# A decoder layer on eight cores: relu, product and copy of each feed-forward chunk at other stages of the dequantization

## The chip, the cores and the metric

The kernel runs on the eight cores of one Trainium2 chip. Each core computes 128 of the 1024 token rows and sends nothing to the others. The metric is the device time in microseconds of the slowest core; lower is better. PE, DVE, ACT, POOL and SP in the profile are TensorE, VectorE, ScalarE, GpSimd and SyncE.

## The reference, cut to what matters

A decoder layer: causal self-attention, a cross step against a fake-quantized context, and a feed-forward part, each followed by an addition and a layer norm. The change lies in the feed-forward part. Its weights come as 4-bit codes with a scale for each block of 64, and each of the three products has a low-rank addition:

```python
Wg = (NF4[g_codes] * g_absmax).T        # Wu and Wd alike
y1 = x1 @ Wg + x1 @ g_lora_a @ g_lora_b
y2 = x1 @ Wu + x1 @ u_lora_a @ u_lora_b
x3 = relu(y1) * y2
y3 = x3 @ Wd + x3 @ d_lora_a @ d_lora_b  # 1024 -> 2752 -> 1024
```

## The kernel before, in words

**Tiles.** The feed-forward weights are cut into 66 tiles of 128 x 1024. The hidden width, padded to 2816, is cut into chunks 0 to 5: five of 512 columns and one of 256. A full chunk has four tiles of gate weights and four of up weights, chunk 5 two of each, and 22 tiles f0 to f21 hold the down weights.

**Making a tile.** Each core makes every tile from its codes. The values of the 4-bit table are built as a bent line plus three terms. ScalarE writes the bent line into a ring of 20 tile buffers (`bend`, L167) and then three terms, one after the other, into one of two PSUM buffers (`term`, L183). VectorE adds each term to the tile (`step`, L199). GpSimd multiplies the finished tile by its scales (`scale`, L225) and only then may TensorE read it. The very last tile is scaled by VectorE itself (`scale_last`, L218). Two tiles make a duo, worked on together in three stages, one for each term. A stage of ScalarE is two terms, and with them, in the second and the third stage of a duo, a bend for the next duo. A stage of VectorE is two steps. So a duo costs ScalarE eight and VectorE six instructions of 128 x 1024.

**What is made when.** Tile making begins at the start of the program and runs beside attention and the cross step. When the feed-forward stage begins, 16 duos are done: f0 to f15 have gone to HBM (`spill`) and come back later into ten buffers (`late`), and chunks 0 and 1 lie in the ring. Seventeen duos are left, here called duos 0 to 16, with stages 0 to 50. Duos 0 to 3 make chunk 2, duos 4 to 7 chunk 3, duos 8 and 9 the gate tiles of chunk 4, duos 10 and 11 its up tiles, duo 12 the gate tiles of chunk 5, duo 13 its up tiles, and duos 14 to 16 make f16 to f21.

**What is done with a chunk c.** TensorE multiplies x by the gate tiles (`gate_up(c, 0)`) and the up tiles (`gate_up(c, 1)`, both L1003); the low-rank additions (`low_rank`, L1017) stand between the two. ScalarE takes the relu of the gate result (`relu`, L1089, called relu(c) here). VectorE multiplies it by the up result (`hidden`, L1124). TensorE transposes that product (`turn_h`, L1032), ScalarE copies it into `hT` (`copy_h`, L1095, called copy(c)), and TensorE multiplies it by the down tiles (`down`, L1041).

**What sets the order.** All of it is written out by hand. TensorE's order for a chunk c from 2 on is:

```python
gate_up(c, 0)
turn_h(c - 1)
down(range(per * (c - 2), per * (c - 1)))   # four tiles
gate_up(c, 1)                               # low_rank(c) ahead of it
```

After the last chunk follow `down` of f16, `turn_h(5)`, `down` of f17, the low-rank product of the hidden values (`low_rank_down`, L1048), `down` of f18 and f19, and for each half of the output the last two down tiles and a low-rank matmul (L1078). ScalarE and VectorE go through their stages in order. Three lists of stage numbers (L938 to L940) say after which stage of their own the chunk's work stands in their instruction stream: `gate_ready` for relu on ScalarE, `ready` for hidden on VectorE, `turned` for copy on ScalarE. The waits of these three are:

```python
act.wait_ge(gate_done, c + 1)        # relu(c): first half of low_rank(c)
wait(act, h_turned_done, c - 1)
dve.wait_ge(relu_done, c + 1)        # hidden(c): and all tiles of chunk c used
dve.wait_ge(deq.weight_used, (first_tile + [first_down])[c + 1])
act.wait_ge(h_turned_done, c + 1)    # copy(c): turn_h(c)
```

On TensorE, `gate_up(c + 1, 0)` waits for relu(c), `low_rank(c)` for copy(c - 1), `turn_h(c)` for hidden(c), and every tile for its multiply. SP loads the codes of the duo after next once ScalarE has read the ones that lie in the buffer.

Of the kernel before, what the change touches and what calls it, by code (L numbers as in the profile page):

```python
# [54 lines left out]
EARLY = A_DUOS + B_DUOS + X_DUOS  # L55
# [17 lines left out]
STEPS = len(TERMS)  # L73
# [801 lines left out]
def ffn_phase(nc, deq, ln2, x1, ident, gu_lora_a, gu_lora_b, d_lora_a, d_lora_b, out):  # L875
# [5 lines left out]
    with ExitStack() as ctx:  # L881
# [53 lines left out]

        gate_ready = [EARLY * STEPS + n for n in (4, 11, 20, 29, 38, 45)]  # L938
        ready = [EARLY * STEPS + n for n in (7, 14, 22, 31, 40, 47)]
        turned = [EARLY * STEPS + n for n in (8, 17, 25, 35, 42, 49)]  # L940
        LAST = DUOS * STEPS


# [206 lines left out]
def program(nc, xT, xqT, x, w_qkv, w_o, mask_dram, ctx_dram, rope_k, rope_q, s1, z1, s2, z2, codes, scales,  # L1150
            gu_lora_a, gu_lora_b, d_lora_a, d_lora_b, out):
    with ExitStack() as ctx:
        sb = lambda n, s, d=F32: ctx.enter_context(nc.sbuf_tensor(n, s, d))
        spill = nc.dram_tensor("spill", (SPILL, P, W), F32, kind="Internal").ap()
        deq = Dequantizer(ctx, nc, codes, scales, spill)
        ident = sb("ident", [P, P])
        ident_b = sb("ident_b", [P, P], BF16)
        x1 = sb("x1", [P, D])
        ln2 = Norm(ctx, nc, "ln2")
        with ExitStack() as front:  # L1160
            fsb = lambda n, s, d=F32: front.enter_context(nc.sbuf_tensor(n, s, d))
            qT = fsb("qT", [P, PAIRS, T])
            kT = fsb("kT", [P, PAIRS, S])
            v = fsb("v", [P, ST, D])
            q_first = fsb("q_first", [P, PAIRS, T])
            head_mask = fsb("head_mask", [P, 2])
            mask, qc = fsb("mask", [P, S]), fsb("qc", [P, 16])
            mask_landed, scales_landed = (front.enter_context(nc.semaphore(n)) for n in ("mask_landed", "scales_landed"))
            projection_phase(nc, deq, ident, ident_b, x1, qT, q_first, head_mask, kT, v, mask, mask_landed, qc, scales_landed,
                             xT, xqT, w_qkv, rope_k, rope_q, mask_dram, (s1, z1, s2, z2))  # L1170
            ctx_q, col_term = fsb("ctx_q", [P, KT, D], BF16), fsb("col_term", [P, D])
            with nc.psum_tensor("o_acc", [P, 2, BANK], F32) as o_acc:
                attention_phase(nc, deq, ident, ident_b, qT, q_first, kT, v, x1, o_acc, ctx_q, col_term, mask, mask_landed, qc,
                                scales_landed, x, w_o, ctx_dram)
                cross_phase(nc, deq, ln2, x1, o_acc, ctx_q, col_term, qc, ident_b)
        ffn_phase(nc, deq, ln2, x1, ident, gu_lora_a, gu_lora_b, d_lora_a, d_lora_b, out)
# [100 lines left out]
```

## Time and profile before

| what | value |
|---|---|
| time, median of 3 runs | 434.22 us (433.8 to 446.55) |
| the profiled execution, its own time | 438.0 us |
| its span on the slowest core, core 0 | 435.8 us |
| spans of the other seven cores | 425.2 to 430.2 us |
| granted TensorE clock, mean of core 0 | 0.932 |
| busy share: TensorE, VectorE, ScalarE, GpSimd | 80%, 74%, 68%, 42% |
| feed-forward stage on core 0 | from about 265 us to the end |

The span runs from the first to the last instruction of a core; the execution's own time is 2.2 us longer. A row of a timeline merges neighbouring instructions of one kind: start, time from the first one's start to the last one's end, engine, line, operation, output and inputs, shape, count, and in brackets how long the engine stood idle before it and what released it. Records of two neighbours overlap a little, so the pace of an engine is read from start to start. A matrix product in float32 gives two records for each matmul of the program.

### The profile page before, as it was taken

The page shows a single profiled execution, that of the slowest core. Times are in us where ns is not written, and L with a number is a line of the kernel's source. Part 1 is how long each engine was busy: PE and PEld are TensorE (multiplying, and loading weights), DVE is VectorE, ACT ScalarE, POOL GpSimd, SP SyncE. Part 2 cuts the span into 40 slices and gives each one's busy share as a digit, 9 for nine tenths or more (in the row PEclk, how much of TensorE's full clock was granted, in tenths as well). Part 3 has the DMA queues.
Part 4 walks back from the last instruction along what each step waited for, and adds up shares of the span by engine and source line. Part 5 has one row for each costly group of instructions (what it writes and reads, how often), then busy time and mean ns, then how long its engine had stood idle before and what let it go on. Part 6 is the DMA issues. An engine that isn't in the chain of part 4 may idle for free. (4 is left out here: it accounts for less than half of the span.)

```text
span 435.8 us, 3739 instructions; the slowest of 8 cores (425.2 to 435.8 us)
## 1 busy us (share of the span) xinstructions
PE 347.2 (80%) x1088; PEld 174.0 (40%) x1094; DVE 323.5 (74%) x387; ACT 294.3 (68%) x348; POOL 184.0 (42%) x106
## 2 busy tenths in 40 slices
PE   1999499979999847878678355959999979779493
PEld 0345454664444314544443123424444434245161
DVE  0448758898666759799992479887888789788844
ACT  1556347765878738487891143999899999999910
POOL 1032216323444438556850044445654565456520
PEclk9999699989999997899989866988999999999798
DMA  8999995798665589347474335769647465352001
GB/s 240 307 338 290 293 303 194 208 265 289 226 193 185 180 211 341 125 145 234 145 244 168 116 153 136 282 253 362 233 146 298 144 208 185 105 195 96 0 2 48
DMA packets 26644, 88.07 MB, mean 202 GB/s; under 512 B 3712, under 2 KB 4864, under 8 KB 26560
## 3 DMA queue, kind: packets, MB, share of 16 engines
q1 hardware_dynamic: 25472, 83.64, 59.7%
q10 hardware_dynamic: 1152, 4.19, 2.8%
q8 instruction: 9, 0.15, 0.2%
q14 instruction: 11, 0.09, 0.1%
HBM read 76.29 MB, written 8.91 MB: 196 GB/s over the span
## 5 line engine op out<-in xcount | busy, mean ns | idle before, releaser
L225 POOL TENSOR_TENSOR ring<-ring,scale_rows 128x1024 f32<-128x1024 f32 x65 | 153.0, 2375 | 202.2 <-DVE ring L199 141.5
L199 DVE SCALAR_TENSOR_TENSOR ring<-terms,ring 128x1024 f32<-128x1024 f32 x132 | 158.2, 1221 | 44.8 <-ACT terms L183 44.3
L183 ACT ACTIVATE terms<-code 128x1024 f32<-128x1024 int32 x132 | 134.3, 1020 | 33.4 <-DVE ring L199 31.0
L199 DVE SCALAR_TENSOR_TENSOR ring<-terms,code 128x1024 f32<-128x1024 f32 x66 | 78.5, 1216 | 21.1 <-ACT terms L183 20.8
L1003 PE MATMUL gu<-ring,x2T 128*128 128x512 f32 (+1 forms) x192 | 82.1, 582 | 5.7 <-ACT h L1089 2.9
L167 ACT ACTIVATE ring<-code 128x1024 f32<-128x1024 int32 x66 | 68.9, 1043 | 16.9 <-DMA code<-in_codes 16.9
L183 ACT ACTIVATE terms<-ring 128x1024 f32<-128x1024 f32 x66 | 66.3, 1019 | 13.7 <-DVE ring L199 13.4
L393 PE MATMUL qkv_acc<-x_all,w_qkv_slots 128*128 128x512 f32 x128 | 58.5, 619 | 9.9 <-DMA w_qkv_slots<-in_w_qkv 9.9
L1003 PEld LDWEIGHTS gu<-ring,x2T 128*128 128x128 f32 x192 | 37.0, 198 | 49.1 <-issue 42.7
L395 PE MATMUL qkv_acc<-w_qkv_slots,x_all 128*128 128x512 f32 x96 | 41.9, 592 | 0.0
L393 PEld LDWEIGHTS qkv_acc<-x_all,w_qkv_slots 128*128 128x128 f32 x128 | 25.2, 199 | 41.7 <-issue 31.0
L1041 PE MATMUL y_acc<-late,hT 128*128 128x512 f32 x64 | 28.1, 592 | 0.0
L395 PEld LDWEIGHTS qkv_acc<-w_qkv_slots,x_all 128*128 128x128 f32 x96 | 18.2, 190 | 22.5 <-issue 22.5
L643 PE MATMUL out_ps<-col_term,v 128*64 128x128 f32 x128 | 19.3, 310 | 4.1 <-DVE oT L727 4.1
L643 PEld LDWEIGHTS out_ps<-col_term,v 128*64 128x64 f32 x128 | 15.3, 154 | 6.9 <-issue 6.9
L651 PE MATMUL o_acc<-wo_slots,oT 128*128 128x512 f32 x32 | 14.9, 607 | 3.9 <-DMA wo_slots<-in_w_o 3.9
L634 PE MATMUL turned<-ident,x 128*128 128x128 f32 x44 | 7.4, 295 | 13.0 <-ACT col_term L697 11.2
L1041 PEld LDWEIGHTS y_acc<-late,hT 128*128 128x128 f32 x64 | 11.9, 191 | 13.4 <-issue 13.4
L603 POOL TENSOR_SCALAR ctx_raw<-ctx_raw 128x1024 f32<-128x1024 f32 x8 | 8.8, 1101 | 17.5 <-DVE ctx_raw L711 17.5
L691 ACT ACTIVATE x<-o_acc,row_max 128x512 f32<-128x512 f32 x11 | 7.5, 685 | 12.6 <-DVE row_max L732 12.6
L597 POOL TENSOR_SCALAR ctx_raw<-ctx_raw,qc 128x1024 f32<-128x1024 f32 x8 | 9.8, 1236 | 12.5 <-DMA ctx_raw<-in_ctx 12.5
L730 DVE TENSOR_REDUCE row_max<-o_acc 128x1 f32<-128x512 f32 x16 | 10.9, 682 | 4.8 <-remote 3.5
(115 smaller groups left out, 309.9 us busy)
## 6 DMA issues: line engine op xcount, KB each, us to landing
code<-in_codes SPq DMA_DIRECT2D x58, 512.0 KB, 5.4
w_qkv_slots<-in_w_qkv SPq DMA_DIRECT2D x18, 512.0 KB, 8.8
spill<-ring SPq DMA_DIRECT2D x16, 512.0 KB, 7.1
late<-spill SPq DMA_DIRECT2D x16, 512.0 KB, 7.4
scale_rows<-in_scales SPq DMA_DIRECT2D x12, 512.0 KB, 6.4
ctx_raw<-in_ctx SPq DMA_DIRECT2D x8, 512.0 KB, 5.1
wo_slots<-in_w_o SPq DMA_DIRECT2D x8, 512.0 KB, 5.2
code<-in_codes ACTq DMA_DIRECT2D x8, 512.0 KB, 5.9
```

What stands on the lines that cost most here:

```text
L167: self.nc.scalar.activation(self.ring[:, p % RING], self.code[:, p % CODES], ACT.Prelu, scale=slope, bias=offset, alpha=below).then_inc(se ...
L183: self.nc.scalar.activation(self.terms[:, p % 2], source, ACT.Prelu, scale=slope, bias=offset, alpha=below).then_inc(self.term_ready, 1)
L199: self.nc.vector.scalar_tensor_tensor(out=acc, in0=self.terms[:, p % 2], scalar=limit, in1=summand, op0=cut, op1=ALU.add).then_inc(self.st ...
L225: self.nc.gpsimd.tensor_tensor(acc, acc, rows, ALU.mult).then_inc(self.weight_ready, 1)
L393: last = nc.tensor.matmul(bank, rows[:, cols], x_all[:, kt], **flags)
L395: last = nc.tensor.matmul(bank, x_all[:, kt, cols], rows, **flags)
L597: nc.gpsimd.tensor_scalar(t, t, qc[:, 5:6], qc[:, 3:4], ALU.mult, ALU.add).then_inc(ctx_scaled, 1)
L643: last = nc.tensor.matmul(out_ps[rows], v[:, j, h * HD:(h + 1) * HD], probT[:, h % 2, j], start=j == 0, stop=j == ST - 1)
L651: last = nc.tensor.matmul(o_acc[:, n], oT[:, p], wo[:, p % WO, n * BANK:(n + 1) * BANK], start=p == 0, stop=p == PAIRS - 1)
L730: nc.vector.tensor_reduce(row_max[:, i:i + 1], score[:, i % 2], AX_X, ALU.max).then_inc(max_done, 1)
L1003: last = nc.tensor.matmul(to, x2T[:, kt], tile[:, k * wide:(k + 1) * wide], start=kt == 0 and m == 0, stop=kt == KT - 1 and m == 1)
L1041: last = nc.tensor.matmul(y_acc[:, i], hT[:, f], tile[:, i * BANK:(i + 1) * BANK], start=f == 0, stop=False)
```

## The change

Each entry of the three lists is a stage number within the feed-forward stage, one for each chunk. Seventeen of the eighteen entries become smaller, by one to five stages; relu(0) stays after stage 4. Nothing else changes: the same instructions with the same waits, and the streams of TensorE, GpSimd and SP are the same.

```diff
-        gate_ready = [EARLY * STEPS + n for n in (4, 11, 20, 29, 38, 45)]
-        ready = [EARLY * STEPS + n for n in (7, 14, 22, 31, 40, 47)]
-        turned = [EARLY * STEPS + n for n in (8, 17, 25, 35, 42, 49)]
+        gate_ready = [EARLY * STEPS + n for n in (4, 10, 17, 25, 33, 41)]
+        ready = [EARLY * STEPS + n for n in (5, 12, 20, 27, 35, 43)]
+        turned = [EARLY * STEPS + n for n in (7, 15, 22, 30, 40, 46)]
```

Three places in the streams, before and after. In them `terms<-ring` is a duo's first stage on ScalarE and `terms<-code` its second and third; on VectorE `ring<-terms,code` is the first stage and `ring<-terms,ring` the other two.

On ScalarE before, stages 33 to 36, with copy(3) (`hT<-gu`) behind stage 35:

```order
L183 ACTIVATE terms<-ring 128x1024 x2
L183 ACTIVATE terms<-code 128x1024 x2
L167 ACTIVATE ring<-code 128x1024
L183 ACTIVATE terms<-code 128x1024
L167 ACTIVATE ring<-code 128x1024
L183 ACTIVATE terms<-code 128x1024
L1095 ACTIVATE hT<-gu 128x512
L183 ACTIVATE terms<-ring 128x1024 x2
```

On ScalarE now, stages 30 and 31, with copy(3) behind the first stage of duo 10:

```order
L183 ACTIVATE terms<-ring 128x1024 x2
L1095 ACTIVATE hT<-gu 128x512
L183 ACTIVATE terms<-code 128x1024 x2
L167 ACTIVATE ring<-code 128x1024
L183 ACTIVATE terms<-code 128x1024
L167 ACTIVATE ring<-code 128x1024
```

Copy(3) now stands five stages sooner. All terms of stage 31 and later are queued behind it.

On VectorE before, from stage 33 on, with hidden(4) (`h<-h,gu`) in duo 13 behind stage 40:

```order
L199 SCALAR_TENSOR_TENSOR ring<-terms,code 128x1024 x2
L199 SCALAR_TENSOR_TENSOR ring<-terms,ring 128x1024 x4
L199 SCALAR_TENSOR_TENSOR ring<-terms,code 128x1024 x2
L199 SCALAR_TENSOR_TENSOR ring<-terms,ring 128x1024 x4
L199 SCALAR_TENSOR_TENSOR ring<-terms,code 128x1024 x2
L199 SCALAR_TENSOR_TENSOR ring<-terms,ring 128x1024 x2
L1124 TENSOR_TENSOR h<-h,gu 128x512
L199 SCALAR_TENSOR_TENSOR ring<-terms,ring 128x1024 x2
```

On VectorE now, from stage 31 on:

```order
L199 SCALAR_TENSOR_TENSOR ring<-terms,ring 128x1024 x4
L199 SCALAR_TENSOR_TENSOR ring<-terms,code 128x1024 x2
L199 SCALAR_TENSOR_TENSOR ring<-terms,ring 128x1024 x4
L1124 TENSOR_TENSOR h<-h,gu 128x512
L199 SCALAR_TENSOR_TENSOR ring<-terms,code 128x1024 x2
L199 SCALAR_TENSOR_TENSOR ring<-terms,ring 128x1024 x4
```

Hidden(4) now stands right behind the last step of duo 11, the duo that makes the last up tiles of chunk 4, and in front of duo 12.

On ScalarE before, stages 42 to 45, with copy(4) behind stage 42 and relu(5) (`h<-gu,gate_rate`) behind stage 45:

```order
L183 ACTIVATE terms<-ring 128x1024 x2
L1095 ACTIVATE hT<-gu 128x512
L183 ACTIVATE terms<-code 128x1024 x2
L167 ACTIVATE ring<-code 128x1024
L183 ACTIVATE terms<-code 128x1024
L167 ACTIVATE ring<-code 128x1024
L183 ACTIVATE terms<-code 128x1024
L183 ACTIVATE terms<-ring 128x1024 x2
L1089 ACTIVATE h<-gu,gate_rate 128x256
```

On ScalarE now, stages 39 to 42:

```order
L183 ACTIVATE terms<-ring 128x1024 x2
L183 ACTIVATE terms<-code 128x1024 x2
L167 ACTIVATE ring<-code 128x1024
L1095 ACTIVATE hT<-gu 128x512
L183 ACTIVATE terms<-code 128x1024
L167 ACTIVATE ring<-code 128x1024
L183 ACTIVATE terms<-code 128x1024
L1089 ACTIVATE h<-gu,gate_rate 128x256
L183 ACTIVATE terms<-ring 128x1024 x2
```

Copy(4) now stands behind stage 40 and relu(5) one stage after it, behind stage 41; before, three stages lay between the two.

## Rows read from the trace of the kernel before

**Rows 1.** Page, part 4: chain of waits that ended last, shares by line.

```profile
DVE ring L199 9%; ACT terms L183 9%; ACT ring L167 5%; PE y_acc L1041 2%; PE gu L1048 1%; ACT h L1089 1%; ACT hT L1095 1%; DVE ln_rstd L488 1%; PE y_acc L1078 0%; DVE ln_rstd L485 0%; DVE h L1124 0%; DVE ffn_y L494 0%; DVE ln_stats L470 0%; DVE ffn_y L1143 0%; PE gu L1032 0%
```

**Rows 2.** Busy time by stretch: us, busy (instructions) of PE, PEld, DVE, ACT, POOL; clock, DMA.

```profile
265.00:410.00 145.00, 123.92 (x328) 57.42 (x328) 122.46 (x111) 132.40 (x145) 77.09 (x33) 0.95 0.58 199
```

**Rows 3.** Timeline of VectorE, merged: start us, us, operation, [idle before <-releaser].

```profile
279.21 2.46 DVE L199 SCALAR_TENSOR_TENSOR ring<-terms,code 128x1024 f32<-128x1024 f32 x2
...
288.27 2.46 DVE L199 SCALAR_TENSOR_TENSOR ring<-terms,code 128x1024 f32<-128x1024 f32 x2
...
305.79 2.35 DVE L199 SCALAR_TENSOR_TENSOR ring<-terms,code 128x1024 f32<-128x1024 f32 x2 [0.30 <-ACT terms L183]
...
314.75 2.35 DVE L199 SCALAR_TENSOR_TENSOR ring<-terms,code 128x1024 f32<-128x1024 f32 x2
...
332.16 2.36 DVE L199 SCALAR_TENSOR_TENSOR ring<-terms,code 128x1024 f32<-128x1024 f32 x2 [0.30 <-ACT terms L183]
...
340.53 2.46 DVE L199 SCALAR_TENSOR_TENSOR ring<-terms,code 128x1024 f32<-128x1024 f32 x2
...
349.50 2.46 DVE L199 SCALAR_TENSOR_TENSOR ring<-terms,code 128x1024 f32<-128x1024 f32 x2
...
363.70 1.23 DVE L199 SCALAR_TENSOR_TENSOR ring<-terms,ring 128x1024 f32<-128x1024 f32 x1
...
366.73 2.46 DVE L199 SCALAR_TENSOR_TENSOR ring<-terms,code 128x1024 f32<-128x1024 f32 x2
...
409.96 2.35 DVE L199 SCALAR_TENSOR_TENSOR ring<-terms,code 128x1024 f32<-128x1024 f32 x2
...
417.01 2.35 DVE L218 TENSOR_TENSOR ring<-ring,scale_rows 128x1024 f32<-128x1024 f32 x1
```

**Rows 4.** Timeline of ScalarE, merged, about duo 11 and the copy of chunk 4.

```profile
366.90 1.03 ACT L183 ACTIVATE terms<-ring 128x1024 f32<-128x1024 f32 x1 [0.40 <-DVE ring L199]
...
371.13 1.01 ACT L183 ACTIVATE terms<-code 128x1024 f32<-128x1024 int32 x1
...
393.76 0.58 ACT L1095 ACTIVATE hT<-gu 128x512 f32<-128x512 f32 x1
```

**Rows 5.** Timeline of GpSimd, merged: multiplies of duos 10 and 12.

```profile
365.00 4.69 POOL L225 TENSOR_TENSOR ring<-ring,scale_rows 128x1024 f32<-128x1024 f32 x2 [4.07 <-DVE ring L199]
...
382.13 4.68 POOL L225 TENSOR_TENSOR ring<-ring,scale_rows 128x1024 f32<-128x1024 f32 x2 [3.97 <-DVE ring L199]
```

**Rows 6.** Timeline of TensorE, merged, feed-forward stage.

```profile
293.70 1.12 PE L1032 MATMUL gu<-ident,h 128*128 128x128 f32 x4 [5.26 <-DVE h L1124]
...
316.61 0.63 PE L1032 MATMUL gu<-ident,h 128*128 128x128 f32 x4
...
357.46 7.13 PE L1003 MATMUL gu<-ring,x2T 128*128 128x512 f32 x16 [2.91 <-ACT h L1089]
...
384.63 1.97 PE L1003 MATMUL gu<-ring,x2T 128*128 128x256 f32 x8 [1.84 <-POOL ring L225]
386.87 1.99 PE L1003 MATMUL gu<-ring,x2T 128*128 128x256 f32 x8 [0.27 <-POOL ring L225]
...
397.12 0.70 PE L1017 MATMUL gu<-gu_lora_b,gu_lora_t 32*128 32x256 f32 x4
...
410.10 0.70 PE L1032 MATMUL gu<-ident,h 128*128 128x128 f32 x2 [6.21 <-DVE h L1124]
...
427.85 1.12 PE L1078 MATMUL y_acc<-d_lora_b,d_lora_t 64*128 64x512 f32 x2
```

**Rows 7.** TensorE in single microseconds, columns as in group 2.

```profile
291.00:292.00 1.00, 0.00 (x0) 0.00 (x0) 1.00 (x2) 1.00 (x2) 0.22 (x1) 0.75 1.00 385
...
298.00:299.00 1.00, 1.00 (x3) 0.52 (x2) 1.00 (x2) 0.71 (x1) 1.00 (x1) 0.83 1.00 365
```

**Rows 8.** The same about the wait of 2.91 us.

```profile
356.00:357.00 1.00, 0.00 (x0) 0.00 (x0) 0.33 (x2) 1.00 (x2) 0.75 (x1) 1.00 0.00 0
```

**Rows 9.** Timeline of TensorE on core 1, merged: first transposes of h.

```profile
282.33 1.13 PE L1032 MATMUL gu<-ident,h 128*128 128x128 f32 x4 [4.71 <-DVE h L1124]
```

## The prediction

> **What bounds the kernel now.** I read the chain of waits first [rows 1]. Its long shares are VectorE's steps, ScalarE's terms and ScalarE's bends, so in the feed-forward stage the end is set by the making of tiles. The view by stretches [rows 2] agrees: from 265 to 410 us ScalarE is busy 132.4 of 145 us (91%), VectorE 122.5, TensorE 123.9. ScalarE and VectorE hand terms to each other, and whatever holds up one of them holds up every later tile.
>
> VectorE's timeline [rows 3] gives the pace: 332.16 to 340.53 is a duo of 8.37 us, with a hidden after its second stage that costs nothing. Seventeen such duos run up to the last multiply, which starts at 417.01 and ends at 419.36. TensorE then still has work until 427.85 + 1.12 = 428.97 [rows 6], a tail of 9.61 us. The trace shows why: at 410.10 TensorE had stood 6.21 us, waiting for hidden(5).
>
> So the change can gain in that tail, and it can lose wherever a relu, hidden or copy comes to stand ahead of what it waits for. The second I work out first.
>
> **How long a tile takes to reach TensorE.** Call s the start of a duo's third step on VectorE. Duo 10 has no relu or copy in it: s = 363.70 [rows 3]. GpSimd begins at 365.00 (s + 1.30) and needs 4.69 us for both tiles [rows 5]. TensorE starts a second tile 0.06 us after its multiply: 382.13 + 4.68 = 386.81 against 386.87 [rows 5, 6]. The second tile of a duo is thus in TensorE at s + 6.05. Full-width matmuls run 16 records, four tiles, in 7.0 us, so a tile is 1.75 us; a chunk-5 tile is 1.99 and the four transposes are 0.63 [rows 6].
>
> TensorE has nothing else to do then. Chunks 0 to 3 and the down tiles of chunks 0 and 1 are some 83 us of work from 268 us (four times 14.0 + 1.1 + 0.6, two times 7.0, and about 6 for the low-rank products and the slow start), that is until about 351. In the old order it is held until the first wait for a tile, at 384.63 in chunk 5 [rows 6]. In the new order nothing holds it, and the second pair of chunk 4 (duo 9, begun at 349.50 [rows 3]) can't be there before 358: from chunk 4 on it waits for tiles.
>
> **The four new waits.** Times count from s of the duo named.
>
> Copy(3), on ScalarE behind stage 30. It needs turn_h(3), which stands behind gate_up(4, 0) and so behind duo 9's second tile: 6.05 + 1.75 + 0.63 = 8.43. ScalarE is there when its second term of the next duo ends: 366.90 + 1.03 - 363.70 = 4.23 [rows 4]. Wait: 4.2 us. Behind it are the terms of stage 31, VectorE's steps on them, GpSimd's multiplies and SP's code loads, so all of it is paid.
>
> Hidden(4), on VectorE behind stage 35, needs all up tiles of chunk 4, the last of them duo 11's second: 6.05 + 1.75 = 7.80. VectorE is there when both third steps are done: 366.73 - 363.70 = 3.03 [rows 3]. Wait: 4.8 us. Behind it is duo 12; ScalarE stops after two terms, since the two term buffers are full.
>
> Copy(4), behind stage 40, needs turn_h(4), which follows duo 12's second tile: 6.05 + 1.99 + 0.63 = 8.67. ScalarE is there after two code terms and a bend: 371.13 - 363.70 = 7.43 [rows 4]. Wait: 1.2 us.
>
> Relu(5), one stage later, needs the first half of low_rank(5), which stands behind four down tiles, as turn_h(4) was late: 7.0 + 0.35 (half of the 0.70 at 397.12 [rows 6]) = 7.35 after copy(4) starts. ScalarE needs 0.48 for the copy (393.76, its start to the next instruction's, 394.24, estimated from its 0.58 record) and three instructions of about 1.0 [rows 4]: 3.5. Wait: 3.85 us.
>
> The sum is 14.1 us. The other thirteen moves wait for nothing: up to chunk 3 TensorE works on tiles made long before (hidden(3) comes at about 353 and its tiles are used by 351), hidden(5) follows relu(5) by about two stages, more than the 4.0 us that chunk 5's up tiles take, and copy(5) needs one tile of duo 14 and two transposes (1.30 + 2.35 + 0.06 + 1.75 + 0.4 = 5.9) and comes at 7.43, with 1.6 to spare.
>
> **What the places themselves cost.** Against 8.37 us, a relu after a second stage makes a duo 9.06 long (279.21 to 288.27), a hidden after a third 8.96 (305.79 to 314.75), a copy after a second 8.97 (340.53 to 349.50); one copy and one relu after thirds cost 0.67 together (314.75 to 332.16, two duos). Before, duos 1 to 15 take 409.96 - 279.21 = 130.75, which is 5.2 over fifteen times 8.37 [all rows 3]. Now there are three relus after seconds (2.1) and one after a third (0.4), three hiddens after thirds (1.8), three full copies and a short one after seconds (2.1), relu(5) (0.3), and five items after first stages. For the last no single row is given; 0 (a hidden after a second) and 0.69 (a relu after a second) bound each, and as none of them comes when both engines are free I take 0.2 each, near the lower end. That is 7.7, 2.5 more than before; with the bounds 1.5 to 4.0. I take +2.4.
>
> **What the tail gives back.** TensorE now waits for the last tile too. After it come half of f21 (0.87), a low-rank matmul (1.12), both halves' last four records (1.75) and another low-rank matmul (1.12), and 0.1 of hand-over: 5.0 instead of 9.61, so -4.6.
>
> At the full clock that is 14.1 + 2.4 - 4.6 = +11.9 us.
>
> **What the clock adds.** When TensorE stood 5.26 us before 293.70, its granted clock fell on the way (0.75 in the microsecond from 291) and was back only in the one from 298 (0.83) [rows 6, 7]: about 4.6 us of work at 1.2 GHz instead of 2.4. On core 1 a wait of 4.71 did the same, four transposes taking 1.13 us instead of 0.63 [rows 9]. A wait of 2.91 did not: 1.00 [rows 6, 8]. The new order makes TensorE wait about 4.4 us ahead of duo 9 and of duo 11, 10 ahead of duo 12 and 7 ahead of duo 14. At half clock a duo's first tile takes 3.5 us, so the second starts 1.15 late and runs its first 1.1 us slowly: copy(3) and hidden(4) wait 1.7 longer, copy(4) by the same reckoning 1.95, and copy(5), with 2.15 us of work doubled, 0.6 beyond its margin. Together 6.0. I take it whole: the first two waits are much nearer to 4.71 than to 2.91. The bounds are 0 and 6.0.
>
> The Trainium skill (TensorE: Matmul & The Clock Gate, section "HAM oscillation — how this bites in real kernels") has a rule that speaks against this change: a TensorE that stands too long between bursts is throttled each time, so that every burst starts cold. By that rule the sum is +17.9, and without it +11.9; the rows of 5.26 and 4.71 us agree with it.
>
> **The sum.** 11.9 + 6.0 = +17.9 us, on the profiled execution 438.0 + 17.9 = 455.9. That execution lies 3.8 us over the median of 434.22; against the median I forecast 452.1 us, slower by 4.1%.
>
> **The rivals.**
> - *The clock stays up.* The waits of 4.4 us are too short, and the later bursts recover at once: +11.9, 446.1 us. For it stands the wait of 2.91, against it that of 4.71.
> - *The clock stays down* from duo 9 to the end, as the bursts are short and far apart. Copy(3) then waits 3.5 longer, hidden(4) 2.9, copy(4) 4.2, relu(5) 7.35, copy(5) 0.6, and the tail is 4.9 longer: 11.9 + 23.5 = +35.4, 469.6 us. Against it: at 298 the clock came back during a burst of half a chunk [rows 7]. The same page (section "A second HAM failure mode: psum-queue depth-cycling") has such a case of a clock that swings between short bursts.
> - *One wait covers the others.* ScalarE's wait at copy(3) lets the tiles get ahead, and hidden(4), copy(4) and relu(5) find them ready: 4.2 + 1.7 + 2.4 - 4.6 = +3.7, 437.9 us. Against it: each of them hangs on tiles that are made behind the wait before it.
> - *Not slower.* The tiles are there one duo earlier than I read. All turns on the way from s to TensorE: if it were under 4.23 - 1.75 - 0.63 = 1.85 us for a second tile, copy(3) would not wait, and the others would need even less. Then 2.4 - 4.6 = -2.2 is left, 432.0 us; were the places free as well, -9.8, 424.4. For it: the old order shows only two short waits for tiles. Against it: the 6.05 read from two duos.
>
> That the change doesn't do what it says is out: the streams show the instructions moved.
>
> **How the numbers follow.** Forecast 0.67, clock up 0.21, clock down 0.03, one wait covers 0.05, not slower 0.04 (a quarter of it with free places). A measurement tells apart about 2%, 8.7 us. Slower by more is 0.67 + 0.21 + 0.03 = 0.91, within it 0.08, faster by more 0.01. The range reaches below the clock-up case by its unknown places (446.1 - 0.9 and some for the reading) and above the forecast by the 1.6 that the places may cost more, and as much for a clock that stays down longer: 444.5 to 457.
>
> **What would show it.** Right: ScalarE idle ahead of L1095 about 4 to 6 us before duo 10's second stage, ahead of L1095 and L1089 in duo 13, and VectorE idle ahead of L1124 by 5 to 6.5; duos 10, 11 and 13 last 13 to 16 us; TensorE waits for GpSimd from chunk 4 on; it ends about 5 us after the last multiply. Wrong: duos that keep to 9 us through chunk 4, or a hidden(4) that starts at once.

## The result and the profile after

The changed kernel takes 455.61 us (median of 4 runs, 452.37 to 469.49), beside 434.85 us of the kernel before (433.8 to 446.55): a ratio of 1.046, with an interval of 1.038 to 1.054. That is slower by 20.8 us; 17.9 were forecast, and the time lies inside the range. In some runs of this study, and in nearly all of the session of the first four kernels (where the kernel before took 455.54 us), the cores of a die or of both show a mean granted clock of only 0.80 to 0.90: lengths are then read from the other cores, the two ratios of that session (1.002 and 1.023) compare runs at that lower clock, and some kernels have no ratio.

The profiled execution took 456.06 us, its slowest core is core 7 with a span of 453.8 us. The chain of waits, which led the reading of before [rows 1], is of little use now. Its line by engine reads:

```profile
issue 23%; POOL 15%; PE 2%; DVE 1%; POOLq 1%; ACT 0%
```

It names 42% of the span, and none of the stalls that follow. The list of waits is the better view here. Of the changed kernel's feed-forward stage (core 7, 275 to 455 us) it says which engine stood at which line for what, with the total, the number of times and the longest:

```profile
PE gu L1003 <- POOL ring L225: 22.0, 7, 9.8
...
ACT terms L183 <- DVE ring L199: 16.9, 28, 7.5
...
ACT hT L1095 <- PE gu L1032: 9.3, 3, 5.4
PE y_acc L1041 <- POOL ring L225: 9.1, 2, 6.9
...
DVE h L1124 <- PE gu L1003: 6.8, 1, 6.8
ACT h L1089 <- PE gu L1017: 4.1, 1, 4.1
```

Three lines are new: ScalarE stands at copies (L1095) and at a relu (L1089), and VectorE at a hidden (L1124). A fourth has grown: TensorE stands for GpSimd's multiplies 22.0 + 9.1 us, where core 0 of before stood 2.1 + 0.5 us in the same stage. It is a circle: each copy, relu or hidden waits for matmuls, the matmuls wait for tiles, and the tiles stand behind the waiting instruction. ScalarE's timeline of the changed kernel places its four waits (it answers to [rows 4]):

```profile
362.54 0.60 ACT L1095 ACTIVATE hT<-gu 128x512 f32<-128x512 f32 x1 [5.37 <-PE gu L1032]
...
402.30 0.60 ACT L1095 ACTIVATE hT<-gu 128x512 f32<-128x512 f32 x1 [3.40 <-PE gu L1032]
...
409.79 0.47 ACT L1089 ACTIVATE h<-gu,gate_rate 128x256 f32<-128x256 f32 x1 [4.09 <-PE gu L1017]
...
424.57 0.39 ACT L1095 ACTIVATE hT<-gu 128x256 f32<-128x256 f32 x1 [0.48 <-PE gu L1032]
```

These are copy(3), copy(4), relu(5) and copy(5). VectorE's timeline has the fifth, hidden(4), and the pace (it answers to [rows 3]); a duo begins at a row `ring<-terms,code`:

```profile
266.63 0.74 DVE L1131 TENSOR_SCALAR x<-x,ln_rstd 128x1024 f32<-128x1024 f32 x1
...
355.96 2.46 DVE L199 SCALAR_TENSOR_TENSOR ring<-terms,code 128x1024 f32<-128x1024 f32 x2
364.08 2.36 DVE L199 SCALAR_TENSOR_TENSOR ring<-terms,ring 128x1024 f32<-128x1024 f32 x2 [5.66 <-ACT terms L183]
...
369.95 2.46 DVE L199 SCALAR_TENSOR_TENSOR ring<-terms,code 128x1024 f32<-128x1024 f32 x2
...
385.43 0.69 DVE L1124 TENSOR_TENSOR h<-h,gu 128x512 f32<-128x512 f32 x1 [6.77 <-PE gu L1003]
386.03 2.35 DVE L199 SCALAR_TENSOR_TENSOR ring<-terms,code 128x1024 f32<-128x1024 f32 x2
...
394.39 2.46 DVE L199 SCALAR_TENSOR_TENSOR ring<-terms,code 128x1024 f32<-128x1024 f32 x2
...
411.22 2.36 DVE L199 SCALAR_TENSOR_TENSOR ring<-terms,code 128x1024 f32<-128x1024 f32 x2 [4.26 <-ACT terms L183]
...
436.07 2.28 DVE L218 TENSOR_TENSOR ring<-ring,scale_rows 128x1024 f32<-128x1024 f32 x1
...
449.91 0.81 DVE L494 TENSOR_SCALAR ffn_y<-ffn_y,ln_mv,ln_rstd 128x1024 f32<-128x1024 f32 x1
```

Duo 10 takes 369.95 - 355.96 = 13.99 us, duo 11 takes 16.08, duo 12, without a wait, 8.36, duo 13 takes 16.83. The row at 364.08 shows how a wait is passed on: ScalarE stood 5.37 us at copy(3), and VectorE 5.66 us for the terms behind it.

Two lengths are read from such rows on every core from here on: *tile making*, from the scaling of x (L1131) to the start of the last multiply (L218), and the *end*, from there to the start of the output's scaling (L494). Core 7 has 436.07 - 266.63 = 169.4 and 449.91 - 436.07 = 13.8. Core 0 of before had 146.8 and 14.9, from the start of the last multiply at 417.01 [rows 3] and two more rows of VectorE:

```profile
270.19 0.74 DVE L1131 TENSOR_SCALAR x<-x,ln_rstd 128x1024 f32<-128x1024 f32 x1
...
431.96 0.81 DVE L494 TENSOR_SCALAR ffn_y<-ffn_y,ln_mv,ln_rstd 128x1024 f32<-128x1024 f32 x1
```

So tile making grew by 22.6 us, and the end shrank by only 1.1. TensorE's timeline of the changed kernel shows the end (it answers to [rows 6]):

```profile
348.25 1.96 PE L1003 MATMUL gu<-ring,x2T 128*128 128x512 f32 x4 [2.80 <-POOL ring L225]
...
356.63 5.40 PE L1003 MATMUL gu<-ring,x2T 128*128 128x512 f32 x8 [4.17 <-POOL ring L225]
...
379.26 6.06 PE L1003 MATMUL gu<-ring,x2T 128*128 128x512 f32 x8 [4.32 <-POOL ring L225]
...
395.17 6.62 PE L1003 MATMUL gu<-ring,x2T 128*128 128x256 f32 x16 [9.85 <-POOL ring L225]
...
437.42 2.99 PE L1041 MATMUL y_acc<-ring,hT 128*128 128x512 f32 x4 [2.15 <-POOL ring L225]
440.34 2.07 PE L1078 MATMUL y_acc<-d_lora_b,d_lora_t 64*128 64x512 f32 x2
442.33 3.53 PE L1041 MATMUL y_acc<-ring,hT 128*128 128x512 f32 x4
445.79 1.12 PE L1078 MATMUL y_acc<-d_lora_b,d_lora_t 64*128 64x512 f32 x2
```

The 6.21 us for hidden(5) [rows 6] are gone; TensorE now stands 2.15 us for the last tiles. But four records of L1041 then take 2.99 and 3.53 us, where 1.98 is the full speed, and two of L1078 take 2.07 instead of 1.12. The single microseconds (the length of the stretch, then the busy time of TensorE, of its weight loads, of VectorE, ScalarE and GpSimd, then the granted clock) say why (they answer to [rows 7, 8]):

```profile
348.00:349.00 1.00, 0.75 (x2) 0.49 (x3) 0.98 (x2) 0.96 (x2) 1.00 (x2) 1.00 0.61 172
...
356.00:357.00 1.00, 0.37 (x1) 0.37 (x2) 1.00 (x2) 0.86 (x1) 1.00 (x2) 0.87 0.86 238
357.00:358.00 1.00, 1.00 (x2) 0.40 (x2) 0.98 (x2) 0.17 (x1) 1.00 (x1) 0.50 0.61 246
...
360.00:361.00 1.00, 1.00 (x3) 0.39 (x2) 0.00 (x0) 0.00 (x0) 0.00 (x0) 0.93 0.00 0
...
437.00:438.00 1.00, 0.58 (x2) 0.30 (x2) 1.00 (x1) 0.00 (x0) 0.27 (x1) 1.00 0.00 0
438.00:439.00 1.00, 1.00 (x3) 0.36 (x2) 0.35 (x1) 0.00 (x0) 0.00 (x0) 0.83 0.00 0
439.00:440.00 1.00, 1.00 (x2) 0.00 (x0) 0.00 (x0) 0.00 (x0) 0.00 (x0) 0.50 0.06 16
```

After the wait of 4.17 us the clock is down (0.50 at 357) and back by 361. After the wait of 2.80 it is up (1.00 at 348). After that of 2.15 TensorE starts again at full clock, and the clock falls more than a microsecond later, in the middle of the last matmuls.

Core 7 is one of eight. The same 2.80 us ahead of duo 8's first tile came with a fall to 0.50 on cores 2 to 5. On cores 2 and 3 the clock was up again when duo 9 came, and copy(3) waits only 4.28 us there; core 3's row:

```profile
358.76 0.60 ACT L1095 ACTIVATE hT<-gu 128x512 f32<-128x512 f32 x1 [4.28 <-PE gu L1032]
```

Over the eight cores the waits of copies, relu and hidden add up to 17.2 to 20.3 us, and tile making takes 166.5 to 169.6.

### The profile page after: what moved, and what is told of

Read it like the earlier page. It is cut to its first block and busy times, and to the rows that moved or that the text cites. A ratio compares the mean times of both kernels' runs of the same rounds, so it can differ in the third digit from the quotient of the medians.

```text
span 453.8 us, 3745 instructions; the slowest of 8 cores (442.9 to 453.8 us)
## 1 busy us (share of the span) xinstructions
PE 359.5 (79%) x1094; PEld 177.8 (39%) x1094; DVE 319.2 (70%) x387; ACT 295.0 (65%) x348; POOL 184.0 (41%) x106
## 5 line engine op out<-in xcount | busy, mean ns | idle before, releaser
L1003 PE MATMUL gu<-ring,x2T 128*128 128x512 f32 (+1 forms) x192 | 88.3, 616 | 22.6 <-POOL ring L225 22.0
L1003 PEld LDWEIGHTS gu<-ring,x2T 128*128 128x128 f32 x192 | 39.5, 213 | 69.7 <-issue 49.5
L1041 PE MATMUL y_acc<-late,hT 128*128 128x512 f32 x64 | 28.1, 592 | 0.0
L1041 PE MATMUL y_acc<-ring,hT 128*128 128x512 f32 x24 | 16.2, 810 | 9.1 <-POOL ring L225 9.1
L643 PE MATMUL out_ps<-col_term,v 128*64 128x128 f32 x128 | 17.7, 288 | 3.2 <-DVE oT L727 3.2
L651 PE MATMUL o_acc<-wo_slots,oT 128*128 128x512 f32 x32 | 16.2, 653 | 1.3 <-DMA wo_slots<-in_w_o 1.2
L1041 PEld LDWEIGHTS y_acc<-late,hT 128*128 128x128 f32 x64 | 11.9, 191 | 13.4 <-issue 13.4
L643 PEld LDWEIGHTS out_ps<-col_term,v 128*64 128x64 f32 x128 | 13.9, 142 | 6.1 <-issue 6.1
L391 PE MATMUL qkv_acc<-x_own,w_qkv_slots 128*128 128x128 f32 x64 | 11.1, 339 | 6.5 <-DMA w_qkv_slots<-in_w_qkv 6.5
L603 POOL TENSOR_SCALAR ctx_raw<-ctx_raw 128x1024 f32<-128x1024 f32 x8 | 8.8, 1099 | 14.7 <-DVE ctx_raw L711 14.7
```

What stands on the lines that cost most here:

```text
L391: last = nc.tensor.matmul(bank[:, 0:T], rows[:, cols], x_own[:, kt], **flags)
L603: nc.gpsimd.tensor_scalar(t, t, 1.0, ROUND, ALU.mult, ALU.add).then_inc(ctx_rounded, 1)
L643: last = nc.tensor.matmul(out_ps[rows], v[:, j, h * HD:(h + 1) * HD], probT[:, h % 2, j], start=j == 0, stop=j == ST - 1)
L651: last = nc.tensor.matmul(o_acc[:, n], oT[:, p], wo[:, p % WO, n * BANK:(n + 1) * BANK], start=p == 0, stop=p == PAIRS - 1)
L1003: last = nc.tensor.matmul(to, x2T[:, kt], tile[:, k * wide:(k + 1) * wide], start=kt == 0 and m == 0, stop=kt == KT - 1 and m == 1)
L1041: last = nc.tensor.matmul(y_acc[:, i], hT[:, f], tile[:, i * BANK:(i + 1) * BANK], start=f == 0, stop=False)
```

## The experiments

The theory: each of copy(3), hidden(4), copy(4) and relu(5) stands ahead of tiles on which it depends, and they are paid one after the other; TensorE's own pauses then lower its clock, which lengthens the first three and adds a short one at copy(5). The rivals are those of the prediction. Lengths below are in us, by core; tile making and end of before are 146.8 to 146.9 and 14.7 to 15.6.

**One wait, or four.** Three kernels keep the three lists of the changed kernel in part.

Chunks 0 to 2, relu(3) and hidden(3) at their new places, the rest as before:

```diff
-        gate_ready = [EARLY * STEPS + n for n in (4, 11, 20, 29, 38, 45)]
-        ready = [EARLY * STEPS + n for n in (7, 14, 22, 31, 40, 47)]
-        turned = [EARLY * STEPS + n for n in (8, 17, 25, 35, 42, 49)]
+        gate_ready = [EARLY * STEPS + n for n in (4, 10, 17, 25, 38, 45)]
+        ready = [EARLY * STEPS + n for n in (5, 12, 20, 27, 40, 47)]
+        turned = [EARLY * STEPS + n for n in (7, 15, 22, 35, 42, 49)]
```

> The new places for chunks 0 to 2 and for relu(3) and hidden(3); copy(3) and all of chunks 4 and 5 back at the old ones. Theory (four waits for tiles not yet made): no wait ahead of copy(3), hidden(4), copy(4), relu(5); the tail after the last multiply is 9 to 10 us again, as hidden(5) is late again; 434 to 437 us, ratio to before 0.995 to 1.01. Rival (the places themselves cost the time, early chunks too): above 440 us.

Measured: 459.82 us beside 455.54 of the kernel before, ratio 1.002, interval 0.996 to 1.008. On cores 0 to 3 tile making is 148.1 to 148.2 (+1.3) and the end 14.3 to 14.9. TensorE's wait for hidden(5) stands there as before; core 2's timeline:

```profile
406.22 0.70 PE L1032 MATMUL gu<-ident,h 128*128 128x128 f32 x2 [6.21 <-DVE h L1124]
```

So these ten moves cost little and give nothing.

The same with copy(3) (`turned` 35 to 30) and relu(4) (`gate_ready` 38 to 33) at their new places as well:

```diff
-        gate_ready = [EARLY * STEPS + n for n in (4, 10, 17, 25, 38, 45)]
-        turned = [EARLY * STEPS + n for n in (7, 15, 22, 35, 42, 49)]
+        gate_ready = [EARLY * STEPS + n for n in (4, 10, 17, 25, 33, 45)]
+        turned = [EARLY * STEPS + n for n in (7, 15, 22, 30, 42, 49)]
```

> The new places, but hidden(4), copy(4), relu(5), hidden(5) and copy(5) back at the old ones, so that of the waits only copy(3)'s is left. Theory (each wait is paid for itself): copy(3) waits 5 to 6 us, nobody else; 440 to 442 us, ratio about 1.015. Rival (one common shortage of tiles, which shows up at whatever comes next): the waits reappear at hidden(4) or relu(4) and the time stays above 448 us. Rival (one wait covers the others): if copy(3)'s wait is the one that carries the rest, the time is that of the changed kernel, 452 to 456.

Measured: 468.79 us beside 455.54, ratio 1.023, interval 1.015 to 1.030. On cores 2 and 3 tile making is 153.3, that is 5.2 more than without copy(3), and ScalarE (core 2) stands once:

```profile
369.80 0.60 ACT L1095 ACTIVATE hT<-gu 128x512 f32<-128x512 f32 x1 [5.38 <-PE gu L1032]
```

So 5.2 of the 5.38 us are paid: nothing to speak of hides the wait or makes it up behind it.

Copy(4) and relu(5) as close to their tiles as in the changed kernel, with copy(3) and hidden(4) late enough not to wait:

```diff
-        gate_ready = [EARLY * STEPS + n for n in (4, 11, 20, 29, 38, 45)]
-        ready = [EARLY * STEPS + n for n in (7, 14, 22, 31, 40, 47)]
-        turned = [EARLY * STEPS + n for n in (8, 17, 25, 35, 42, 49)]
+        gate_ready = [EARLY * STEPS + n for n in (4, 10, 17, 25, 36, 41)]
+        ready = [EARLY * STEPS + n for n in (5, 12, 20, 27, 39, 43)]
+        turned = [EARLY * STEPS + n for n in (7, 15, 22, 34, 40, 46)]
```

> The new places, but relu(4) behind stage 36, copy(3) behind 34 and hidden(4) behind 39, so that of the waits only those of copy(4) and relu(5) are left. Theory: copy(4) waits about 3, relu(5) 3.9 to 4.1, copy(3) and hidden(4) nothing; the tail is shorter by 1 to 4.6 us; 438 to 442 us, ratio 1.01 to 1.02. Rival (the waits of chunk 5 are a consequence of those of chunk 4): no wait there either, and with the shorter tail 430 to 434.

Measured: 448.52 us (441.38 to 456.22) beside 435.56 of before, without a ratio. Tile making is 155.2 to 156.9 on all eight cores. Core 5's ScalarE:

```profile
391.12 0.60 ACT L1095 ACTIVATE hT<-gu 128x512 f32<-128x512 f32 x1 [2.80 <-PE gu L1032]
...
398.61 0.47 ACT L1089 ACTIVATE h<-gu,gate_rate 128x256 f32<-128x256 f32 x1 [4.09 <-PE gu L1017]
```

Copy(4) and relu(5) wait here without the two waits ahead of them. With the two kernels above and the changed kernel they make a row: 148.1 with none of the four, 153.3 with the first, 155.2 to 156.9 with the last two, 166.5 to 169.6 with all. So copy(3) is a charge of its own, and so are copy(4) and relu(5) together. Hidden(4) was not tried alone; some 6 to 7.5 us are left for it, and its rows in the changed kernel show 6.10 to 7.12. That one wait covers the others is refuted, and the measured ratio refutes that the change isn't slower.

**The clock's share.** The changed kernel with throwaway matmuls in five of TensorE's pauses (those of 4.17, 4.32, 9.85, 6.95 and 2.15 us above), so that it stands little or not at all there; their results are overwritten by the matmuls that follow. Nothing that counts depends on them:

```diff
+            def fill(bank, count):
+                to = gu[:, bank].rearrange("p (k n) -> p k n", n=T)
+                for _ in range(count):
+                    nc.tensor.matmul(to, x2T[:, 0], x2T[:, 0:4], start=True, stop=True)
...
+                    if c == NC - 2 and kt == 4:
+                        pe.wait_ge(*((h_done, c) if m == 0 else (relu_done, c + 1)))
+                        fill(1 - m, 4)
+                    if c == NC - 1 and m == 0 and kt == 0:
+                        fill(0, 10)
...
+            pe.wait_ge(relu_done, NC)
+            fill(0, 7)
...
+            fill(1, 2)
```

> The changed kernel with matmuls on x2T whose results are overwritten, put into TensorE's five long waits (4 ahead of the second pair of gate tiles and of up tiles of chunk 4, 10 ahead of chunk 5, 7 ahead of f16, 2 ahead of the last two tiles). Theory (half clock lengthens each wait): the granted clock stays at 1.00 there, the waits shrink to 4.2, 4.8, 1.2 and 3.9, the tail to 5 us; 445 to 448 us, ratio to before 1.025 to 1.03. Rival (the clock plays no part in the waits): 453 to 457 us, or more as the fillers delay tiles.

Measured: 476.8 beside 455.54 us, without a ratio. Only cores 2 and 3 can be read: tile making 163.6 and end 10.5. Two cores are thin ground, so the same kernel was run again:

> The filled kernel once more, on another chip. Theory: waits of 4.2, 4.8, 1.2 and 3.9 us, the clock at 1.00 through the long waits, tail 5 us; 445 to 448 us, ratio 1.025 to 1.03. Rival (the clock plays no part): 453 to 457 us.

Measured: 459.86 us (452.57 to 461.38), before 435.56, without a ratio, so the time itself says nothing. But six cores of the profiled run had the full clock through the five filled pauses, and agree: tile making 163.6, end 10.5 to 10.6. Core 4's ScalarE and then its VectorE (hidden(4), L1138 here):

```profile
360.77 0.60 ACT L1109 ACTIVATE hT<-gu 128x512 f32<-128x512 f32 x1 [4.29 <-PE gu L1043]
...
396.38 0.60 ACT L1109 ACTIVATE hT<-gu 128x512 f32<-128x512 f32 x1 [1.02 <-PE gu L1043]
...
403.87 0.47 ACT L1103 ACTIVATE h<-gu,gate_rate 128x256 f32<-128x256 f32 x1 [4.09 <-PE gu L1028]
```

```profile
381.89 0.69 DVE L1138 TENSOR_TENSOR h<-h,gu 128x512 f32<-128x512 f32 x1 [5.00 <-PE gu L1014]
```

With the clock up the four waits are 4.29 + 5.00 + 1.02 + 4.09 = 14.4 us, where the changed kernel has 5.37 + 6.77 + 3.40 + 4.09 + 0.48 = 20.1 in five. So the clock's part of the waits is 5.7 us on core 7, and 2.8 to 5.9 over the eight cores (17.2 to 20.3 less 14.4). Copy(3) on cores 2 and 3 of the changed kernel, 4.28 us at the full clock and without any filler, shows that the fillers themselves take nothing off it. Relu(5) is the same 4.09 in both: between copy(4) and it TensorE doesn't stand.

**The end.** The changed kernel with the last of these fillers alone, two throwaway matmuls ahead of the last two tiles:

```diff
+            fill(1, 2)
```

> The changed kernel with two matmuls on x2T, whose results are overwritten, between the low-rank product and the last two down tiles, in TensorE's wait of 2.15 us for the last tiles, and nothing else. Theory (the tail kept 8.6 of its 9.6 us because the clock fell behind that short wait): from the last multiply's start to the last row of the layer norm 10.4 to 10.6 us on the undisturbed cores instead of 12.0 to 13.8; the waits of copy(3), hidden(4), copy(4), relu(5) as in the changed kernel; 451 to 454 us, ratio to before 1.035 to 1.045. Rival (the tail is TensorE's work after the last tile): 13.8 stays.

Measured: 450.97 us, ratio 1.039, interval 1.034 to 1.044; the end is 10.5 or 10.6 on all eight cores, instead of 13.8 on six of them and 12.0 on two, and the waits further up are much what they were (tile making 165.7 to 169.8). TensorE on the slowest core, core 6 (L989 is the filler):

```profile
435.73 1.98 PE L989 MATMUL gu<-x2T 128*128 128x512 f32 x4
437.95 2.18 PE L1047 MATMUL y_acc<-ring,hT 128*128 128x512 f32 x4 [0.24 <-POOL ring L225]
...
441.12 1.98 PE L1047 MATMUL y_acc<-ring,hT 128*128 128x512 f32 x4
443.03 1.12 PE L1085 MATMUL y_acc<-d_lora_b,d_lora_t 64*128 64x512 f32 x2
```

The last matmuls run at full speed, and the end is 3.3 us shorter for work that does nothing. With the pause filled, the clock no longer falls there on any core: the fall came from the pause.

**Chunk 5 alone,** to see what the gain of the change is worth without its waits: the kernel before, with relu(5) one stage sooner, hidden(5) two and copy(5) one.

```diff
-        gate_ready = [EARLY * STEPS + n for n in (4, 11, 20, 29, 38, 45)]
-        ready = [EARLY * STEPS + n for n in (7, 14, 22, 31, 40, 47)]
-        turned = [EARLY * STEPS + n for n in (8, 17, 25, 35, 42, 49)]
+        gate_ready = [EARLY * STEPS + n for n in (4, 11, 20, 29, 38, 44)]
+        ready = [EARLY * STEPS + n for n in (7, 14, 22, 31, 40, 45)]
+        turned = [EARLY * STEPS + n for n in (8, 17, 25, 35, 42, 48)]
```

> The kernel before with chunk 5 alone moved: relu(5) 45 to 44, hidden(5) 47 to 45, copy(5) 49 to 48, late enough that nothing waits. Theory (the tail is TensorE's wait for hidden(5) plus the clock lost in it): the tail falls from 9.6 to 5 us and the time by 4.6, to 430 us, ratio 0.99; if the clock falls in the wait for the last tile, the tail is 8 to 9 and the gain about 1 us. Rival (the tail is low-rank work that TensorE must do after the last tile anyway): no change, 434 to 435.5.

Measured: 455.45 beside 455.54 us, without a ratio: it settles nothing. Again in another session:

> The kernel before with chunk 5 alone moved, once more, on another chip. Theory: nothing waits at relu(5), hidden(5) or copy(5); the tail falls from 9.6 to 5 us if the clock holds, to 8 or 9 if it falls in the wait for the last tile: 430 to 433.5 us. Rival (low-rank work after the last tile is the tail): 434 to 435.5.

Measured: 433.21 us, ratio 0.993, interval 0.990 to 0.996. Nothing waits, tile making is 146.7 on every core, and the end is 10.6 to 13.8. Cores 3 and 5 of this one run have the same tile making and the same wait ahead of the last tiles. TensorE on core 3, which has 10.6, and on core 5, which has 13.8:

```profile
409.92 2.18 PE L1041 MATMUL y_acc<-ring,hT 128*128 128x512 f32 x4 [2.92 <-POOL ring L225]
```

```profile
407.07 3.13 PE L1041 MATMUL y_acc<-ring,hT 128*128 128x512 f32 x4 [2.93 <-POOL ring L225]
```

and a single microsecond from within these matmuls (columns as above), core 3 first:

```profile
411.00:412.00 1.00, 1.00 (x3) 0.27 (x2) 0.00 (x0) 0.00 (x0) 0.00 (x0) 1.00 0.00 0
```

```profile
408.00:409.00 1.00, 1.00 (x2) 0.50 (x2) 0.00 (x1) 0.00 (x0) 0.00 (x0) 0.50 0.00 0
```

The same wait, 2.92 and 2.93 us, after the same matmuls: one core keeps its clock, the other loses it, and its end is 3.2 us longer. The same lists with three fillers ahead of the last two tiles:

> The kernel before with chunk 5 alone moved, and three such matmuls in the wait for the last tiles (2.9 us). Theory: the stretch behind the last multiply is 10.4 to 10.6 us on every undisturbed core, where without them it was 10.6 to 13.8; 430 to 432 us, ratio 0.985 to 0.992. Rival: no difference to the kernel without them, 433.

Measured: 428.4 us, ratio 0.989, interval 0.985 to 0.993; tile making 146.7 and end 10.6 on all eight.

**Places after the tiles.** Each relu and copy behind the first stage of a duo on ScalarE, meant to be late enough for its tiles:

```diff
-        gate_ready = [EARLY * STEPS + n for n in (4, 11, 20, 29, 38, 45)]
-        ready = [EARLY * STEPS + n for n in (7, 14, 22, 31, 40, 47)]
-        turned = [EARLY * STEPS + n for n in (8, 17, 25, 35, 42, 49)]
+        gate_ready = [EARLY * STEPS + n for n in (6, 12, 21, 30, 36, 45)]
+        ready = [EARLY * STEPS + n for n in (6, 12, 22, 30, 40, 46)]
+        turned = [EARLY * STEPS + n for n in (9, 18, 24, 33, 42, 51)]
```

> Other places for all six chunks: relu behind stages 6, 12, 21, 30, 36, 45, hidden behind 6, 12, 22, 30, 40, 46, copy behind 9, 18, 24, 33, 42, 51: each early enough for TensorE, late enough that no tile is missing, and as far as possible where ScalarE or VectorE is free. Theory: no wait of 0.5 us or more at a relu, hidden or copy; the places cost 2 to 4 us less than in the kernel before; the tail is 5 to 9 us; 426 to 432 us, ratio 0.98 to 0.995. Rival (the places of before cannot be bettered, the tail is bound by TensorE): 433 to 436.

Measured: 430.03 us, ratio 0.988, interval 0.985 to 0.990; tile making 146.5 to 148.2, end 11.2. It was expected to have no wait of half a microsecond, and has one or two on each core, of up to 2.7 us; core 3's ScalarE, copy(2) and copy(3):

```profile
336.77 0.60 ACT L1095 ACTIVATE hT<-gu 128x512 f32<-128x512 f32 x1 [0.66 <-PE gu L1032]
...
363.86 0.60 ACT L1095 ACTIVATE hT<-gu 128x512 f32<-128x512 f32 x1 [1.37 <-PE gu L1032]
```

The last kernel moves these two copies three stages later (with smaller moves of the others) and fills the last pause:

```diff
-        gate_ready = [EARLY * STEPS + n for n in (4, 11, 20, 29, 38, 45)]
-        ready = [EARLY * STEPS + n for n in (7, 14, 22, 31, 40, 47)]
-        turned = [EARLY * STEPS + n for n in (8, 17, 25, 35, 42, 49)]
+        gate_ready = [EARLY * STEPS + n for n in (3, 12, 21, 30, 39, 45)]
+        ready = [EARLY * STEPS + n for n in (7, 13, 21, 31, 40, 45)]
+        turned = [EARLY * STEPS + n for n in (9, 18, 27, 36, 42, 50)]
...
+            fill(1, 2)
```

> Places for all chunks again: relu behind stages 3, 12, 21, 30, 39, 45, hidden behind 7, 13, 21, 31, 40, 45, copy behind 9, 18, 27, 36, 42, 50, and two such matmuls in the wait for the last tiles. Theory: no wait at copy(2) and copy(3), which cost the other free places 0.7 and 1.4 us; tile making 143 to 146 us from the scaled input to the last multiply, the stretch behind it 10.4 to 11.2; 426 to 430 us, ratio 0.98 to 0.988. Rival (tile making is at its floor already): 430 to 432, as with the other free places.

Measured: 426.59 us, ratio 0.985, interval 0.981 to 0.989; tile making 144.4 to 145.1, end 10.5 to 10.6 on all eight cores. It is the fastest of the kernels here. Copy(2) and copy(3) no longer wait. Tile making is about 2 us below that of before; all relus and copies but copy(5) stand behind the first stage of a duo, but that this is the reason was not tried apart.

## Why the prediction came out as it did

- **What bounds the kernel.** Tile making sets the end in every kernel here; whatever stopped ScalarE or VectorE made the stage longer by about its length.
- **The four waits.** Forecast 4.2, 4.8, 1.2 and 3.85 at the full clock, 14.1 in all; the filled kernel shows 4.29, 5.00, 1.02 and 4.09, 14.4 in all. Each holds what the reckoning from the third step named: transposes behind the second tile, up tiles, four down tiles.
- **The other thirteen** wait for nothing but copy(5), 0.48 us against 0.6, which the clock causes as forecast. Duos 11 and 13 took 16.08 and 16.83 us, a little over the 13 to 16 given, and hidden(4) 6.77, a little over the 5 to 6.5.
- **The places.** Forecast +2.4. Tile making grew by 22.6 us on core 7, of which 20.1 are waits: 2.5 are left. Its upper bound of 4.0 doesn't follow from its own rows: 6.7 for the other items, five times 0.69 and less 5.2 make 4.95.
- **The clock in the waits.** Forecast 6.0, measured 20.1 - 14.4 = 5.7 on core 7, at the places named: after pauses of 4.17, 4.32, 9.85 and 6.95 us. In part that is luck. The four pieces are 1.08, 1.77, 2.38 and 0.48 where 1.7, 1.7, 1.95 and 0.6 were forecast, and on cores 2 and 3 copy(3) lost nothing to the clock. The clock-up rival, +11.9, is met by the filled kernel alone: 163.6 - 146.8 + 10.5 - 14.9 = +12.4. The clock-down rival is refuted: the clock was back by 361. The Trainium skill's rule that too long a pause makes each burst start cold (TensorE: Matmul & The Clock Gate, section "HAM oscillation — how this bites in real kernels") agrees with the rows at 357 to 361. The last burst does not follow it: behind 2.15 us it began at 1.00 and fell to 0.50 on the way.
- **The tail: the term that was mis-sized.** Forecast -4.6, from 9.61 us between the last multiply's end and TensorE's end to 5.0. After, that stretch is 446.91 - 438.35 = 8.56, so -1.05, and the sign that TensorE ends about 5 us after the last multiply did not come. The 5.0 is right for the full clock: with the fillers it is 444.15 - 438.89 = 5.26 (start plus length of the rows, the last multiply running from 436.60 to 438.89 on that core). What was wrong is the step behind it. The prediction said that TensorE now waits for the last tile too, but priced what comes after it at the full clock, and counted the clock only behind the four longer pauses; the one short wait among its rows, 2.91 us, was followed by 1.00 [rows 6, 8]. That was one core of eight. Ahead of the same matmuls of the kernel before, cores 1, 3 and 6 stood only 2.20, 2.24 and 2.50 us and fell to 0.50, while the five with 2.69 to 3.40 us kept 1.00. Core 1 of before, TensorE's row and a single microsecond:

```profile
346.14 8.83 PE L1003 MATMUL gu<-ring,x2T 128*128 128x512 f32 x16 [2.20 <-ACT h L1089]
```

```profile
347.00:348.00 1.00, 1.00 (x3) 0.48 (x2) 0.96 (x1) 0.95 (x2) 1.00 (x2) 0.50 0.96 369
```

So the trace that the prediction was read from held the warning. In the changed kernel the wait of 2.15 us on the slowest core, and those of 2.12 to 2.44 on the others, were each followed by a fall: an end of 12.0 or 13.8 instead of 10.5. On core 7 that is 3.3 us.
- **The sum.** +22.6 - 1.1 = +21.5 on core 7; by the medians of all eight cores (161.9 before, 182.3 after) it is +20.4, and +20.8 between the medians of the runs. Forecast +17.9; of the 3.6 between that and +21.5, the tail is 3.5, nearly all of it the clock. The profiled execution took 456.06 us where 455.9 was forecast, and that is luck: the two profiled executions are only 18.1 apart, since core 0 of before came to the stage at 270.19 and core 7 of after at 266.63. Luck holds the time inside the range, too: the two allowances named above the forecast, 1.6 and as much again, lead from 452.1 to 455.3, not to the 457 that was stated, and 455.61 was measured.
- **Open:** why the clock of core 7 falls after 2.15 us and not after 2.80 at 348, why cores 2 to 5 fall after that same 2.80, and why in another kernel one core falls and another doesn't after 2.93 and 2.92. The fillers show that the pause is needed for the fall, and these cores that its length alone doesn't decide.

## What to carry to other kernels

An instruction in the queue of the engine that sets the pace may stand no earlier than its operands are there, and when that is follows from the row of the engine that makes them: here moves of up to five stages turned five instructions that waited for nothing into 20 us of waiting. Where the change leaves an engine with little to do, read what followed its pauses on all eight cores, and price what comes after each at both clock levels, the short pauses at the end too. If such a pause can't be avoided, a throwaway matmul in it may be worth more than it costs, as -3.3 us of the end shows; for the kernel with all five pauses filled no gain in time was measured.

## What the hardware showed that was not expected

The clock fell after TensorE had taken up work again: it resumed at 437.42, the microsecond from 437 shows 1.00, that from 438 shows 0.83 and the next 0.50. On core 4 of the same run, after 2.44 us, the first four records of L1041 took 3.62 us and the later ones the full 1.98: where the low stretch lies against the work differs from core to core, and with it the end, 12.0 or 13.8. Two cores of one run of the kernel with chunk 5 alone moved, after the same matmuls and the same wait of 2.9 us, went on at different clocks, 1.00 and 0.50, and their ends differ by 3.2 us.
